# Where the load of the third group's q matrix stands in the queue of transfers

**Profiler page.** How to read it: one execution, slowest core, us unless ns; L and a number is a source line. 1 busy time by engine, 2 the same in 40 slices (tenths; PEclk the granted TensorE clock), 3 DMA queues, 4 the chain that set the end, 5 groups by cost and what they waited for, 6 DMA issues and landing times.

```text
span 459.7 us, 8370 instructions
## 1 busy us (share of the span) xinstructions
PE 440.4 (96%) x2089; PEld 202.7 (44%) x2089; DVE 400.0 (87%) x867; ACT 289.9 (63%) x698; POOL 250.4 (54%) x318
## 2 busy tenths in 40 slices
PE   7999999998889999999999999999999999997994
PEld 4444444443334444444444444444444444443451
DVE  3988976677889999999999999998999999988686
ACT  5535653656577767777777767777777767773310
POOL 0646523565566665666666565666666565654200
PEclk9999999999899999999999999999999999999998
DMA  8981244449999998999889989889888888685502
GB/s 248 386 267 27 46 109 88 79 67 187 246 140 194 180 181 182 174 178 193 177 172 175 175 172 187 171 184 183 184 166 172 176 171 142 126 136 108 93 1 91
DMA packets 197049, 72.81 MB, mean 158 GB/s; under 512 B 183776, under 2 KB 184160, under 8 KB 196896
## 3 DMA queue, kind: packets, MB, share of 16 engines
q1 hardware_dynamic: 197024, 72.51, 75.8%
HBM read 26.35 MB, written 1.05 MB: 60 GB/s over the span
## 4 chain that ended last, share of the span: by engine, by line
PE 67%; DVE 4%; SPq 3%; issue 2%; DMA 1%; ACT 1%; DVEq 0%; POOL 0%; POOLq 0%
PE o_proj L523 18%; PE pv L506 17%; PE scores L490 16%; PE q_proj L475 7%; PE q_turn L475 7%; PE scores L609 2%; SPq L298 1%; DMA ctx_mem<-stage 1%; SPq L313 1%; DVE stage L1178 1%; ACT ring L828 1%; DVE stage L1300 0%; DVE ring L1172 0%; DVE stage L931 0%; PE q_turn L386 0%
## 5 line engine op out<-in xcount | busy, mean ns | idle before, releaser
L1438 POOL TENSOR_SCALAR stage<-ring,inv_total 128x512 f16<-128x512 f32 x128 | 96.9, 757 | 119.3 <-DVE inv_total L1161 116.2
L828 ACT ACTIVATE ring<-ring,neg_max 128x512 f32<-128x512 f32 x128 | 92.4, 722 | 76.1 <-DVE neg_max L1172 75.9
L1178 DVE SCALAR_TENSOR_TENSOR stage<-ring,inv_wide,stage 128x512 f16<-128x512 f32 x128 | 125.5, 981 | 4.3 <-POOL stage L1438 3.9
L490 PE MATMUL scores<-kT,qT 128*128 (+1 forms) x384 | 103.5, 379 | 0.1
L1172 DVE CUSTOM_DVE_ANT_0 ring<-scores,mask 128x512 f32<-128x512 f32 x128 | 87.4, 682 | 16.6 <-PE scores L490 16.5
L506 PE MATMUL pv<-ctx_mem,vals 128*128 128x512 f16 x384 | 94.7, 384 | 3.4 <-DMA ctx_mem<-stage 2.0
L523 PE MATMUL o_proj<-w_parts,stage 128*128 128x512 f16 x384 | 92.3, 379 | 2.9 <-DVE stage L931 1.9
L1372 POOL TENSOR_TENSOR w_parts<-stage,w_parts 128x512 f16<-128x512 f32 x68 | 79.3, 1167 | 4.8
L506 PEld LDWEIGHTS pv<-ctx_mem,vals 128*128 (+1 forms) x384 | 37.7, 99 | 50.2 <-issue 6.6
L523 PEld LDWEIGHTS o_proj<-w_parts,stage 128*128 128x128 f16 x384 | 37.2, 98 | 49.0 <-DVE stage L931 2.9
L490 PEld LDWEIGHTS scores<-kT,qT 128*128 128x128 f16 x384 | 37.6, 98 | 45.6 <-issue 0.9
(11 more groups left out here) (123 smaller groups left out, 494.1 us busy)
## 6 DMA issues: line engine op xcount, KB each, us to landing
stage<-in_wq SPq DMA_DIRECT2D x36, 256.0 KB, 3.7
stage<-in_wo SPq DMA_DIRECT2D x32, 256.0 KB, 3.9
stage<-in_wk SPq DMA_DIRECT2D x8, 256.0 KB, 6.1
ctx_mem<-stage SPq DMA_TRANSPOSE x128, 3.2
stage<-in_ctx SPq DMA_DIRECT2D x4, 256.0 KB, 5.7
stage<-in_wv SPq DMA_DIRECT2D x4, 256.0 KB, 5.5
ring<-in_wv SPq DMA_DIRECT2D x4, 256.0 KB, 7.4
acc<-in_x SPq DMA_DIRECT2D x1, 1024.0 KB, 10.7
```

Of the source, the lines that this page charges most:

```text
L490: last = nc.tensor.matmul(S[h][:], qT[:, tt, a, h * P:(h + 1) * P], kT[:, s, b * TB:(b + 1) * TB, ds(g, 1), :].rearrange("p t o k -> p t ( ...
L828: nc.scalar.activation(ring[:, h], ring[:, h], ACT.Exp, bias=neg_max[:, h:h + 1], scale=-1.0, accum_out=total[:, h:h + 1]).then_inc(exp_re ...
L1178: nc.vector.scalar_tensor_tensor(probs[:, h, LO], ring[:, h], inv_wide[:, h:h + 1], probs[:, h, HI], ALU.mult, ALU.subtract).then_inc(p_lo, 1)
L1438: nc.gpsimd.tensor_scalar(probs[:, h, HI], ring[:, h], inv_total[:, h:h + 1], P_SCALE, ALU.mult, ALU.mult).then_inc(p_hi, 1)
```

**Starting point.**

- time, median of 3 runs (lowest to highest): 461.49 us (461.44 to 463.96)
- profiled execution: its time, its span: 461.62 us, 459.7 us
- TensorE matmuls busy: 440.4 us (96%)
- VectorE busy: 400.0 us (87%)
- ScalarE busy: 289.9 us (63%)
- GpSimd busy: 250.4 us (54%)
- mean granted TensorE clock: 0.992

**Reference program.**

```python
q = rmsnorm((hidden_states @ q_proj_w.T) per head, q_norm_w)      # 512 rows, 32 heads
k = rmsnorm((cross_attention_states @ k_proj_w.T) per head, k_norm_w)
v = (cross_attention_states @ v_proj_w.T) per head
scores = einsum('bhqd,bhkd->bhqk', q, k) * scale + attention_mask
attn = softmax(scores)
x = x + (attn @ v) @ o_proj_w.T
x = x + where(query_sel & row_sel, layernorm(x) @ weight.T + bias, 0)
```

**Patch.** The four loads of the third group's q matrix stand between the last turns of K and q. The four that stood behind the turns of the first unit fall away; all others stay.

```diff
                         turn_probs(R * u + h, u, tt, h)
                         q, k = q_piece(g, tt, h, first_group, last_group)
-                        if q is not None and not last_group and not (last_load and tt > 0):
+                        if q is not None and not (first_group and tt == 0) and not last_group and not (last_load and tt > 0):
                             load_q_piece(q + 1, k)
...
             turn_k(T - 2, 1)
+            load_q_piece(2, 0)
             turn_k(T - 1, 0)
+            load_q_piece(2, 1)
             turn_q(2, 2, 0)
+            load_q_piece(2, 2)
             turn_k(T - 1, 1)
+            load_q_piece(2, 3)
             sp.dma_start(bias[:], bias_d.partition_broadcast(P)).then_inc(bias_loaded, 16)
             group(0, first_group=True)
```

**Predicted.** The prediction took SyncE's queue, up to the fourth turn's landing at 117.58 us, then nearly full TensorE as the bound. The fourth turn's 1.3 us gain is lost and 0.3 us of VectorE's delay stay: 461.7 us, range 460.2 to 463.2.

**After the run.** Change in run time: +0.7%.

| | before | after |
|---|---|---|
| time, median of 18 runs each (lowest to highest) | 461.47 us (460.08 to 463.96) | 464.63 us (463.61 to 466.29) |
| ratio | | 1.007 (95% interval 1.0056 to 1.0084): 0.7% slower |
| profiled execution: its time, its span | 461.62 us, 459.7 us | 463.61 us, 461.8 us |
| TensorE busy, VectorE busy | 440.4 us, 400.0 us | 440.7 us, 400.8 us |

The engines do the same work. The profiled execution of after is the quickest of its 18 runs, so the traces differ by 2.1 us where the medians differ by 3.2.

The account below looks back on a forecast made before the run.

Parts of the forecast that it names:

- the first piece falls into the queue's wait and costs nothing: SyncE's queue: the first of the four moved q loads falls into the wait before 98.09 us, at no cost.
- the first turn slips by 1.8 us: SyncE's queue: three loads of about 0.6 us issue each move the first unit's first turn from 105.92 to 107.7 us.
- VectorE's 1.48 us of slack absorb most of it, leaving 0.3: VectorE at 122.40 us, behind GpSimd's fifth tile: 1.48 us of slack against 1.8 us of delay leaves some 0.3 us.
- the fourth turn lands 1.3 us earlier, and that this gain is lost: First unit's fourth turn: issued at about 112.2, not 112.70, lands in about 4 us, not 4.88; product at 128.84 awaits VectorE.
- the strongest way to the other side: Three loads delay the first turn's landing by 3 us, not 1.8; VectorE hands on 1.5 or 3 us: 463.5 to 464.5 us.

**Why the prediction was wrong.**

**What set the outcome.** The change puts three 256 KB loads ahead of the first unit's first turn of probabilities (the DMA that transposes them for TensorE) in the one queue. That turn lands 3.3 us later; GpSimd must wait for it before it may overwrite its tile (6.23 us of idle time instead of 2.86), VectorE waits behind GpSimd and TensorE behind VectorE, so TensorE's second product with V starts at 131.04 us instead of 128.84. From there to the end both kernels take the same 330.8 to 330.9 us. Shown by runs: with the three loads back behind the turns and one load left in the new place, GpSimd starts at 110.19 us and the kernel takes 460.82 us, against 461.98 for the kernel before beside it; with the loads in the new place, but a free block that spares GpSimd the wait, TensorE starts that product at 128.59 us; the medians are then 463.01 us, and 462.11 for the old order with the same block.

**That the first piece falls into the queue's wait and costs nothing:** right. It was issued at 94.85, three microseconds ahead of the K turns behind it, and with this load alone in the new place the kernel was not slower (460.82 us beside 461.98).

**That the first turn slips by 1.8 us:** this is the step that failed. It counted three issues of 0.6 us and put the time from the turn's issue to its landing as unchanged. The issue slipped by 2.0 us, near enough, but the landing by 3.3: from the turn's issue to GpSimd's start behind its landing were 4.2 us in the kernel before and 5.5 in the changed kernel. With loads of 16 columns instead of 512, equally many and in the same places, they were 4.8. So some 0.7 us are the bytes of the loads ahead, which the prediction priced at nothing ahead of the first turn, though it counted fewer loads ahead of the fourth turn as a gain; the other 0.6 us stay with small loads, and what makes them no run shows. The Trainium skill's page "DMA: Bandwidth & Descriptors" states under "Queues, rings and completion order" that each DMA engine consumes a ring's descriptors in order. The 0.7 us that went away with the bytes agree with that.

**That VectorE's 1.48 us of slack absorb most of it, leaving 0.3:** the path was right and the slack stood in the trace, but the 0.3 was mis-sized, first of all with the slip. VectorE's row that stood at 122.40 stood at 124.09, 1.7 us later and without slack, and TensorE's second product with V started 2.2 us later, so that 1.1 of the 3.3 us were absorbed in all. The slack was also less sure than it looked. VectorE waited there for scores behind TensorE's first product with V, which ran at half clock in that execution (3.79 us). In the kernel with one load in the new place that product ran at full clock (2.10 us), VectorE's row had no idle time ahead of it, and from GpSimd's start to the second product were 17.62 us instead of 18.70, the same 17.62 as in both traces of the changed kernel. Against such an execution of the kernel before, the whole slip of 3.3 us would by these numbers be the cost; how many of its runs are like that is not shown.

**That the fourth turn lands 1.3 us earlier, and that this gain is lost:** nothing of it reached the end, but there was no such gain to lose. The fourth turn landed 4.3 us after its issue, near the 4 that was counted, but it was issued at 113.62, later than 112.70, because the three turns ahead took 4.97 us to issue, one of them 1.87 us by itself. With the free block, where TensorE's wait ended with that landing, the first product with V started 19.59 us after the K turns in the new order and 19.86 in the old.

**That the strongest way to the other side is a slip of 3 us, with 1.5 or 3 us handed on, 463.5 to 464.5 us:** this is what came, with a landing 3.3 us later and 2.2 us handed on, at 464.63 us; it had been left outside the range, which ended at 463.2. The traces account for 2.1 us of the 3.2 us between the medians; in a second batch the ratio was 1.0053 (1.0031 to 1.0074), with 2.9 us between the medians. The rest is not explained; executions of the kernel before without the half clock, and executions of the changed kernel with a half clock on the path, could each have a part in it, which no run here shows.

**What to carry to other kernels.**

In this queue, which issues in program order, three loads moved ahead of an urgent transfer delayed it twice: by their issue (2.0 us) and once more between its issue and its landing (1.3 us, of which some 0.7 went with the bytes). Only what fitted into a wait of the queue itself was free, here one load of four. Look for every reader of a transfer's landing, also for the engine that waits to overwrite its source: the first landing in a row was on the path, not only the last. And before slack in a trace is counted on, look at what made it: here it came from a product at half clock, which another execution did not have. The Trainium skill's page "DMA: Bandwidth & Descriptors" advises under "Rules for kernel authors" to issue a DMA early and wait for it late; on the evidence of this kernel that holds for a load only where no transfer that is waited for sooner stands behind it.

**What was not expected of the hardware.**

A load of 8 KB (64 bytes in each of 128 rows) occupied the issuing queue as long as one of 256 KB in the same place: 0.58 us. The bytes show in the landing of the turn behind (4.7 us after its issue with small loads ahead, 5.3 to 5.5 with full ones). How long a pair of K turns takes to issue did not follow the loads: 3.34 and 3.44 us in the two traces of the changed kernel, but 2.79 behind the same full loads in the one with the free block, 2.87 behind the small ones, and 2.90 and 3.32 with none, in the kernel before without and with the block. What sets it stays open.

In this stretch TensorE's granted clock fell from 2.4 to 1.2 GHz (0.50 in the profile) in the traces of the kernel before, of the changed kernel and of all variants but one, each time at a product behind a wait of TensorE, and not at the same product: the first product with V in the kernel before (nine in 3.79 us, behind a wait of 1.99), twelve products in the changed kernel (4.33 us, behind 4.14), the second product with V with the small loads (3.77 us, behind 2.10 and 1.60). With one load in the new place, where the waits were 1.73, 1.31 and 0.80 us, it didn't fall. The length of the one wait ahead doesn't tell it: with the small loads, twelve products behind a wait of 2.72 us ran at full clock (2.76 us). Where the fall meets a product on the path, that product takes up to 1.7 us longer, against the 2.2 us that the order of the loads costs in the traces.
